# Router weights moved ahead of the last product for the last six experts of the second token group, in a mixture kernel

**Trace summary.** One profiled execution on the slowest core, in us unless ns is written; L12 is line 12 of the kernel. 1 busy time (PEld: TensorE's weight loads), 2 busy tenths in 40 slices (PEclk: granted clock), 3 DMA queues, 4 the chain that ended last, 5 costly groups with the idle time before them and its releaser, 6 DMA issues. The chain is left out here.

```text
span 419.1 us, 6229 instructions; the slowest of 8 cores (412.0 to 419.1 us)
## 1 busy us (share of the span) xinstructions
PE 367.5 (88%) x2161; PEld 292.7 (70%) x2161; DVE 264.9 (63%) x625; ACT 230.4 (55%) x474; POOL 185.4 (44%) x187
## 2 busy tenths in 40 slices
PE   1998879889989898989898698977878998999996
PEld 0334368667868686767777588877656776899995
DVE  5468579568638445486664866666878576355454
ACT  3668778548546566675551510313666877765420
POOL 2340475477946784465671716002016513344410
PEclk9999999999989999898999879998999999999999
DMA  5895000480000600000000991000200000000001
GB/s 150 212 277 148 2 0 0 125 229 1 2 1 0 188 16 0 2 1 0 2 0 2 259 288 56 2 2 0 102 2 2 1 2 1 2 2 0 2 2 50
DMA packets 21263, 22.30 MB, mean 53 GB/s; under 512 B 2976, under 2 KB 15616, under 8 KB 21104
## 3 DMA queue, kind: packets, MB, share of 16 engines
q1 hardware_dynamic: 21088, 21.85, 18.8%
q10 hardware_dynamic: 144, 0.07, 0.1%
HBM read 21.35 MB, written 0.56 MB: 52 GB/s over the span
## 5 line engine op out<-in xcount | busy, mean ns | idle before, releaser
L1059 POOL TENSOR_TENSOR m_hT_low<-m_hs,m_hT_high 128x512 fp32r<-128x512 f32 x63 | 85.8, 1369 | 47.2 <-ACT m_hT_high L991 47.0
L1185 DVE TENSOR_TENSOR m_hs<-m_hs,bank 128x512 f32<-128x512 f32 x64 | 43.5, 683 | 51.8 <-PE bank L134 28.8
L985 ACT ACTIVATE m_hs<-bank 128x512 f32<-128x512 f32 x64 | 38.2, 596 | 32.0 <-PE bank L134 31.9
L991 ACT CAST m_hT_high<-m_hs 128x512 fp32r<-128x512 f32 x64 | 39.4, 615 | 22.3 <-DVE m_hs L1185 22.2
L1450 POOL CAST l_slots_high<-l_slots_now 128x512 fp32r<-128x512 f32 x8 | 4.9, 611 | 53.8 <-DVE l_slots_now L2068 53.8
L2165 DVE SCALAR_TENSOR_TENSOR second_work<-bank,kept_bu,second_work 128x256 f32<-128x256 f32 x32 | 14.0, 480 | 22.2 <-ACT second_work L1911 22.2
L919 PE MATMUL bank<-m_hT_high,down_high 128*128 128x512 f32 x64 | 26.1, 408 | 1.5 <-DVE stage L1195 1.3
L1911 ACT ACTIVATE second_work<-bank,kept_bg 128x256 f32<-128x256 f32 x32 | 13.4, 471 | 23.5 <-PE bank L134 23.5
L920 PE MATMUL bank<-m_hT_low,down_high 128*128 128x512 f32 x64 | 25.6, 400 | 0.0
L921 PE MATMUL bank<-m_hT_high,down_low 128*128 128x512 f32 x64 | 25.3, 396 | 0.0
L1596 PE MATMUL bank<-l_xT_high,seT 128*128 128x256 f32 x64 | 21.5, 336 | 1.9 <-DVE l_xT_low L2011 1.9
(11 more groups left out here) (517 smaller groups left out, 1121.7 us busy)
## 6 DMA issues: line engine op xcount, KB each, us to landing
spread<-router_rows SPq DMA_DIRECT2D x16, 256.0 KB, 6.6
stage<-in_w_gate_dram SPq DMA_DIRECT2D x8, 256.0 KB, 5.9
stage<-in_w_up_dram SPq DMA_DIRECT2D x8, 256.0 KB, 5.7
stage<-in_w_down_dram SPq DMA_DIRECT2D x8, 256.0 KB, 8.4
wg<-in_Wg_dram SPq DMA_DIRECT2D x1, 2048.0 KB, 12.2
wu<-in_Wu_dram SPq DMA_DIRECT2D x1, 2048.0 KB, 19.1
second_work<-in_bd_dram SPq DMA_DIRECT2D x1, 1024.0 KB, 5.1
const<-in_const_dram SPq DMA_DIRECT2D x1, 704.0 KB, 7.3
```

Of the source, the lines that this page charges most:

```text
L985: nc.scalar.activation(hs[m % DEPTH][:, :], gate_bank[m % 2][:, :], ACT.Silu).then_inc(s["silu"], 1)
L991: nc.scalar.copy(hT[m % DEPTH][0][:, :], hu[m % DEPTH]).then_inc(s["hh"], 1)
L1059: nc.gpsimd.tensor_tensor(hT[m % DEPTH][1][:, :], hu[m % DEPTH], hT[m % DEPTH][0][:, :].bitcast(F32), ALU.subtract).then_inc(s["h"], 1)
L1185: v.tensor_tensor(hu[m % DEPTH], hs[m % DEPTH][:, :], up_bank[m % 2][:, :], ALU.mult).then_inc(s["hu"], 1)
```

**Timings so far.**

| what | value |
|---|---|
| time, median of 3 | 423.44 us (421.22 to 429.46) |
| the profiled execution's own time | 420.88 us |
| its span, slowest core (core 7) | 419.1 us |
| spans of the cores | 412.0 to 419.1 us |
| TensorE busy | 367.5 us, 88% |
| VectorE busy | 264.9 us, 63% |
| ScalarE busy | 230.4 us, 55% |
| GpSimd busy | 185.4 us, 44% |
| units 41 to 63 (start of L1185) | 155.81 to 217.62 us |

**Reference program.**

```python
x = x + L0_attn(layernorm(x))                     # gated linear recurrence
x = x + L0_ffn(layernorm(x))                      # the dense mixture below
x = x + L1_attn(layernorm(x))                     # delta rule, 128x128 states
x = x + L1_ffn(layernorm(x))                      # soft mixture with slots

def L0_ffn(x):                                    # 8 experts, 128 -> 512 -> 128
    router_probs = softmax(einsum('bsh,he->bse', x, w_router))
    gate_weights = softmax(einsum('bsh,he->bse', x, w_gating) / 0.1)
    g = einsum('bsh,ehf->ebsf', x, w_gate)
    u = einsum('bsh,ehf->ebsf', x, w_up)
    expert_out = einsum('ebsf,efh->ebsh', silu(g) * u, w_down)
    cw = router_probs * gate_weights
    cw = cw / (sum(cw, axis=-1, keepdims=True) + 1e-9)
    return einsum('ebsh,bse->bsh', expert_out, cw)
```

**Change tried.** For the last six experts of the second group (e from `INSIDE = 10` on, units 40 to 63), VectorE multiplies each unit's hidden values by the expert's router weights in place, right behind `hidden` and behind a wait on that product. The high and low parts are made of the weighted values. The down products of these 24 units all add up in one PSUM bank. `weigh` and the additions of these experts are gone; one addition (`add_last`) adds the bank to the output of experts 8 and 9.

```diff
--- before.py
+++ after.py
@@ -777,6 +777,10 @@
 
         exponent = sb("exponent", TPI)
 
+        def hidden_done(m, weighed=False):
+
+            return m + 1 + max(0, m - INSIDE * FC0) + weighed
+
         def added(e):
 
             return e // E0 * (E0 - 1) + e % E0
@@ -823,6 +827,7 @@
         later_loads = 16 * (1 + len(LATER))
         gate_bank, up_bank, down_bank = banks[2:4], banks[4:6], banks[6:8]
         ALL = STEPS * UNITS
+        INSIDE = (STEPS - 1) * E0 + 2
 
         with nc.Block() as block:
             @block.sync
@@ -903,29 +908,30 @@
                 def up(m):
                     i, n = divmod(m, UNITS)
                     if m >= 2:
-                        pe.wait_ge(s["hu"], m - 1)
+                        pe.wait_ge(s["hu"], hidden_done(m - 2))
                     product(nc, up_bank[m % 2][:, :], cut(wup, slice(n * P, (n + 1) * P)), cut(xT[i], slice(None))).then_inc(s["u_ps"], 1)
 
                 def down(m):
                     e, k = divmod(m, FC0)
-                    if k == 0 and e >= 2:
+                    if k == 0 and 2 <= e <= INSIDE:
                         pe.wait_ge(s["wtd"], e - 1)
                     if m < ALL - 1:
                         pe.wait_ge(s["h"], m + 1)
                     else:
                         pe.wait_ge(s["h_last"], 1)
                     w, h = cut(wdown, slice(m % UNITS * P, (m % UNITS + 1) * P)), hT[m % DEPTH]
-                    bank = down_bank[e % 2][:, :]
-                    mm(bank, w[0], h[0][:, :], start=k == 0, stop=False)
+                    bank = down_bank[min(e, INSIDE) % 2][:, :]
+                    last = m == ALL - 1 if e >= INSIDE else k == FC0 - 1
+                    mm(bank, w[0], h[0][:, :], start=k == 0 and e <= INSIDE, stop=False)
                     mm(bank, w[0], h[1][:, :], start=False, stop=False)
-                    mm(bank, w[1], h[0][:, :], start=False, stop=k == FC0 - 1).then_inc(s["dn_ps"], 1)
+                    mm(bank, w[1], h[0][:, :], start=False, stop=last).then_inc(s["dn_ps"], 1)
 
                 def turn_out(i, bank):
                     if i < STEPS - 1:
                         pe.wait_ge(s["cwT"], STEPS)
                         pe.wait_ge(s["acc"], added((i + 1) * E0 - 1))
                     else:
-                        pe.wait_ge(s["acc_last"], 2)
+                        pe.wait_ge(s["acc_last"], 1)
                     for t in range(TPI):
                         last = nc.tensor.transpose(bank[:, t * P:(t + 1) * P], oT[i][:, t * P:(t + 1) * P], cst(const, 0))
                     last.then_inc(s["o_ps"], 1)
@@ -985,7 +991,7 @@
                     nc.scalar.activation(hs[m % DEPTH][:, :], gate_bank[m % 2][:, :], ACT.Silu).then_inc(s["silu"], 1)
 
                 def high(m):
-                    act.wait_ge(s["hu"], m + 1)
+                    act.wait_ge(s["hu"], hidden_done(m, m // FC0 >= INSIDE))
                     if m >= DEPTH:
                         act.wait_ge(s["dn_ps"], m - DEPTH + 1)
                     nc.scalar.copy(hT[m % DEPTH][0][:, :], hu[m % DEPTH]).then_inc(s["hh"], 1)
@@ -1073,7 +1079,7 @@
                 for m in range(ALL - 1):
                     low(m)
                     e, k = divmod(m - WEIGH + 1, FC0)
-                    if e >= 0 and k == 0:
+                    if 0 <= e < INSIDE and k == 0:
                         accumulate(e)
                     if m == ROOT:
                         this_norm.inverse_root(pool, nc, 1, exponent[:, :])
@@ -1082,8 +1088,6 @@
                             slot_norm.inverse_root(pool, nc, i, exponent[:, :])
                     if m == NEXT - 2:
                         next_norm.inverse_root(pool, nc, 0, exponent[:, :])
-                for e in range((ALL - 1 - WEIGH) // FC0 + 1, STEPS * E0 - 2):
-                    accumulate(e)
 
             @block.vector
             def _(dve):
@@ -1183,6 +1187,13 @@
                     dve.wait_ge(s["u_ps"], m + 1)
                     dve.wait_ge(s["silu"], m + 1)
                     v.tensor_tensor(hu[m % DEPTH], hs[m % DEPTH][:, :], up_bank[m % 2][:, :], ALU.mult).then_inc(s["hu"], 1)
+                    e = m // FC0
+                    if e >= INSIDE:
+                        for n, wave in enumerate(WAVES):
+                            if e % E0 == wave[0] or e == INSIDE and INSIDE % E0 in wave:
+                                dve.wait_ge(spread_in[n], 16 * len(wave) * STEPS)
+                        dve.wait_ge(s["hu"], hidden_done(m))
+                        v.tensor_tensor(hu[m % DEPTH], hu[m % DEPTH], cwb[STEPS - 1][:, e % E0 * STEP:(e % E0 + 1) * STEP], ALU.mult).then_inc(s["hu"], 1)
 
                 def weigh(e):
                     i, k = divmod(e, E0)
@@ -1194,15 +1205,11 @@
                         dve.wait_ge(s["acc"], added(e - 2))
                     v.tensor_tensor(weighted[e % 2] if k else oT[i][:, :], down_bank[e % 2][:, :], cwb[i][:, k * STEP:(k + 1) * STEP], ALU.mult).then_inc(s["wtd"], 1)
 
-                def add_last(k):
-
-                    e = STEPS * E0 - 2 + k
-                    dve.wait_ge(s["wtd"], e + 1)
-                    if k == 0:
-                        dve.wait_ge(s["acc"], added(e - 1))
-                    else:
-                        dve.wait_ge(s["acc_last"], k)
-                    v.tensor_tensor(oT[STEPS - 1][:, :], oT[STEPS - 1][:, :], weighted[e % 2], ALU.add).then_inc(s["acc_last"], 1)
+                def add_last():
+
+                    dve.wait_ge(s["dn_ps"], ALL)
+                    dve.wait_ge(s["acc"], added(INSIDE - 1))
+                    v.tensor_tensor(oT[STEPS - 1][:, :], oT[STEPS - 1][:, :], down_bank[INSIDE % 2][:, :], ALU.add).then_inc(s["acc_last"], 1)
 
                 def add_out(i, bank):
                     dve.wait_ge(s["o_ps"], i + 1)
@@ -1230,15 +1237,11 @@
                         start.first_inverse(dve)
 
                 for m in range(ALL):
-                    if m == ALL - 1:
-                        weigh(STEPS * E0 - 2)
                     hidden(m)
-                    if m == ALL - 1:
-                        add_last(0)
                     e, k = divmod(m - WEIGH, FC0)
                     first_stage(m)
                     split_late(m)
-                    if e >= 0 and k == 0:
+                    if 0 <= e < INSIDE and k == 0:
                         weigh(e)
                     routing(m)
                     for i in range(STEPS):
@@ -1253,8 +1256,7 @@
 
                 dve.wait_ge(s["hh"], ALL)
                 v.tensor_tensor(hT[(ALL - 1) % DEPTH][1][:, :], hu[(ALL - 1) % DEPTH], hT[(ALL - 1) % DEPTH][0][:, :].bitcast(F32), ALU.subtract).then_inc(s["h_last"], 1)
-                weigh(STEPS * E0 - 1)
-                add_last(1)
+                add_last()
                 add_out(1, banks[1])
                 next_norm.invert(dve, nc, 1)
                 next_norm.apply(dve, nc, X, XN, 1).then_inc(s["xn_next"], 1)
```

**Predicted.** Bound by TensorE in plain units, by VectorE's and ScalarE's order where next-attention steps are strewn in. 2.8 us of delays, less about 1 us returned, plus 0.7 us at the end: +2.5 us, 426.0 us, 8 in 10 within 420.5 to 432.0.

**Outcome.** Change in run time: +1.2%.

The kernel takes 426.95 us after the change (median of 5 runs, 425.94 to 427.97), against 423.44 us before (5 runs now, 420.45 to 447.23). The ratio is 1.0123, 95% interval 1.0076 to 1.0169: slower by some 5 us, within 2%. It compares the five runs after with the three before that stayed near the fastest (420.45 to 423.44 us), since some executions of any kernel here take some per cent longer, at a lower granted clock on some cores. The profiled execution took 426.55 us; its slowest core (core 2) spans 424.6 us.

What follows compares the result with a forecast made beforehand.

Steps and rivals of the forecast that it cites:

- forecast direction: Whole kernel: slower by 2.5 us; chances 0.85 within 2%, 0.11 slower and 0.04 faster by over 2%.
- main term: Units 40 to 63: about four multiplies ahead of strewn next-attention steps delay ScalarE or TensorE, 0.7 us each, 2.8 us.
- The multiplies wait for GpSimd: On VectorE, about half of the 24 multiplies meet GpSimd's low part: 24 x 1.2 = 29 us of VectorE time.
- VectorE's load: In the 75 us window, VectorE's busy time grows from 45.65 to about 70 us, mostly in time it had idle.
- What reaches the end: Of the 24 multiplies, about four ahead of strewn next-attention steps lengthen the kernel, 0.7 us each, 2.8 us.
- The give-back: Between units, four GpSimd additions less and the weighings gone return about 1 us.
- The end: After the last unit's product, its multiply replaces the last weighing (0.69 us); meeting GpSimd's low part adds 0.7 us.
- The rival: TensorE's slack of over a unit swallows all multiplies, VectorE's blocks shorten: not slower, about 420 us; no separate chance given.
- The sum: Whole kernel: delays ahead of strewn steps, less the return from removals, plus the meeting at the end: +2.5 us, 426.0 us.

**Why the forecast direction was right and the main term too small.**

**Main cause.** The kernel became slower, 1.0123 of before, because 24 multiplies of 128x512 were put on VectorE between each unit's product with up and what waits for it. From unit 40 to the last addition to x, called the stretch, the kernel took 68.6 us before, 66.8 with the multiplies left out, and 74.6 after the change: they cost 7.8 us and the removals gave back 1.9. Two costs make up most of the 7.8. With the router weights replaced by an operand in PSUM in 20 of the 24 multiplies, so that these do not meet GpSimd, the stretch took 71.3 us; with the multiply moved ahead of the product, 71.3; with both, 67.8. So taking away the meeting with GpSimd saves 3.4 us, the better place 3.3, and both 6.8; over cores whose granted clock fell at like places it is 4.4, 3.9 and 6.9, so the two overlap a little. About 1.0 us is left, which is no more than the spread among the cores of one kernel, up to 2.1 us. The savings of single edits are shown in this stretch; the whole times tell only that the kernel with both took 1.0026 of before.

**The multiplies wait for GpSimd: right, and near the forecast size.** The prediction put 1.2 us on one and about 29 us on all. Measured: 1.02 us each on core 2, 1.03 as a mean over the cores, 107 of 192 above 0.75 us; 24.5 us in all. With an operand in PSUM they took 686 to 690 ns, and narrowed to 8 columns on SBUF 166 to 1086 ns. That is a wait for the other engine's operation, not a slower rate. What was not forecast is the other direction: GpSimd's low parts of these units grew from 1.34 to 1.47 us on average, and fell back to 1.37 with the operand in PSUM. The Trainium skill, "SBUF — State Buffer", section "Who interferes with whom", says that a VectorE instruction with two SBUF inputs contends with a GpSimd instruction that reads SBUF, that the one to issue first holds the shared ports to its end, and that one SBUF input at most outside the 2-port modes keeps clear. These traces agree, with the 686 ns and the 1086 ns beside it.

**VectorE's load: overestimated.** From 157 to 232 us VectorE was busy 45.65 of 75 us before, and about 70 were forecast; it was 57.56. The forecast had put the added time onto 45.65 us without the removals, and without the stretch growing longer.

**What reaches the end: right in kind, too small in size.** This is the step that failed. The prediction took most multiplies to lie in VectorE's idle time and let about four of them, ahead of steps of the next attention, reach the end at 0.7 us each, 2.8 us. It had priced the wait for GpSimd in VectorE's time, but left it out of this term, and in the stretch the meeting with GpSimd alone is worth 3.4 us. The units from 40 to 63 alone took 61.84 us without multiplies and 68.17 with them, 6.3 us in place of 2.8. One block shows it: a multiply started behind a low part and took 1.07 us, the strewn block behind it began later and met the next low part itself (a 4-column operation took 1.20 us, where it took 0.16 before), and TensorE stood 1.09 us, where it had not stood at all.

**The give-back: about 1 us forecast, 1.3 us measured** among the units (63.15 before, 61.84 without multiplies).

**The end: right.** The last unit's multiply in place of the last weighing, and 0.7 us for the meeting, were forecast as +0.7 us. From the last unit's product to the addition to x it took 5.46 us before and 6.44 after, +1.0; with the multiply ahead of the product 5.03, and with none 4.92. The meeting was there: on six of eight cores the last multiply took 1.53 to 1.64 us, and on the other two the last low part 0.99 in place of 0.68.

**The rival, that TensorE's slack swallows the multiplies and the time falls to about 420 us,** did not come. TensorE stood still 10.3 us in the stretch, where it had 5.5 before, so the slack did not swallow them. It nearly does so under two conditions: with the operand in PSUM and the multiply ahead of the product together, the stretch took 67.8 us and the kernel 423.03, 1.0026 of before; with multiplies 8 columns wide, behind the product and with their waits, 67.9 us and 420.13. It does not carry the full length behind the product, even where 20 of the 24 do not wait: 71.3 us against 66.8 with none.

**The sum.** 426.0 us was forecast, from +2.5 us; the median is 426.95, and the ratio of 1.0123 says +5.2 us on 423.4. That the forecast came within 1 us of the median is luck: it started from 423.44 us, the highest of the three runs before that the ratio counts (420.45, 421.22, 423.44), and this made up for a part of a sum that was half of what happened.

**What to carry to other kernels.**

When work is moved from once per tile to once per unit, count where each new operation stands, not only how many there are: put it into time in which its engine waits anyway, here ahead of the product rather than behind it, with everything that waits for the product behind. If VectorE works beside GpSimd, try an operand in PSUM for what is added (here that bank held no router weights, and what it costs to put them there was not measured), or price every SBUF-only operation with the rest of GpSimd's operation on top, in the path's term as well as in the busy sum. Costs of an added operation, its wait, its place and its length, need not add up from one at a time: wait and place together cost 1.1 us with a narrow operation, the length 1.0 us with next to no wait and in the better place, and all three 7.8. Take them away singly and jointly before judging.

**What the hardware showed that was not expected.**

The wait for GpSimd hits an operation of any size. The multiply of 8 columns took up to 1086 ns against 166 alone, and in the kernel after the change a 4-column scalar_tensor_tensor took 0.97 to 1.21 us on the eight cores, against 0.16 or 0.17 before. The low parts of GpSimd that began inside such an operation grew too, to 1.71 us from 1.29 in one case.

Idle time of TensorE near the end was paid twice in one kernel. With the change for the last two experts alone TensorE was busy 2.46 of 5 us on core 2, waiting up to 1.95 us for GpSimd; its granted clock was 0.79 in that window and 0.53 in the next, and 24 small filler products took 2.78 us, against 1.51 in the kernel before. With the change for all six experts the same core stood 1.54 us near the end, was busy 3.65 of 5 us, and its clock stayed at 1.00. The end of the mixture, from the last unit's product to the addition to x, took 8.13 us as a mean of the cores there, against 6.44 with the change for all six experts, which has more multiplies but no additions left on GpSimd.
